# Expert matmuls of a macaron block on one core: PSUM banks by stage, halves in turn, new turns of the engines, and semaphores raised by a drain of PE

## Chip, core and metric

The kernel runs on one core of one Trainium2 chip. The metric is the device time of one execution in microseconds, lower is better. Before the change three runs gave 1378.17, 1379.91 and 1382.4 us.

## What is computed

x has 32 sequences of 256 tokens with 128 channels (8192 tokens), all f32. The block is a mixture of experts, a windowed attention, and the same mixture of experts again:

```python
x = x + 0.5 * moe(layernorm(x))
x = x + attention(layernorm(x))
x = x + 0.5 * moe(layernorm(x))

def moe(x):        # x [8192, 128], E = 8, H = 512, K = 2
    scores = softmax(x @ Wg + bg)
    topk_probs, topk_idx = top_k(scores, 2)
    h = gelu(einsum('nd,edh->enh', x, W1) + b1)      # exact gelu
    eo = einsum('enh,ehd->end', h, W2) + b2
    return sum over the 2 chosen experts of topk_probs * eo

def attention(x):  # 16 heads of 8 channels; token s sees tokens s-8 .. s
    scores = q . k_window / 0.56, softmax, times v_window, @ Wo
```

## The kernel before

**Data.** The tokens are in 4 groups of 2048, held in SBUF (`x_sb`); a group has 128 partitions by J = 16 tokens. Two groups make a part. For each use f of the experts (f = 0, 1) and each part, every token is routed to its two experts: its row, split into a high and a low f16 half (`hl`), is scattered to a DRAM array sorted by expert (`x_sorted`). Each part is then worked off in 39 tiles of 256 rows of one expert, 156 tiles in all. Their results are scattered back to `y_pairs` and later loaded (`y_in`) and added to x with their gates (combine).

**One tile.** SP loads the tile transposed (`xsT`). PE's `up` (L801) makes h^T in four blocks c of 128 by 256, each of 3 matmuls (high by high, high by low, low by high); two blocks fill one PSUM bank, which is one half u of the tile. ACT applies gelu (L650) into `h_f` and rounds it to f16 (L656), DVE makes the low half (L1195). PE's `down` (L813) adds, for each half of 128 rows, 4 blocks by 3 matmuls of 128 columns (L823) and one matmul for the bias of 64 rows (L825) into `y_bank`. DVE copies y (L1202), POOL scatters it with two indirect DMAs (L508). On PE `down` of a tile stands behind `up` of the next. Semaphores: `h_done` is raised by the last matmul of each half of `up`, `y_done` by the last matmul of `down`; PE waits for `h_gelu` before it writes an h bank again and for `y_ready` before it writes the y bank again.

**Banks.** Of the eight PSUM banks, experts use 0 and 1 for h (`H_BANKS = 2`) and 3 for y; 2 and 4 are for the transposes and the q, k, v projections ahead of attention (`prep_bank`), 5 for routing, 6 and 7 for attention (`score_bank`).

**Attention of a group**, on PE and DVE in turns: DVE multiplies keys (L994) and PE adds channels with ident as the weight (L729); DVE takes the scores, subtracts the maximum (L1022, L1024), ACT takes the exponential, DVE multiplies by values (L1034), PE adds over the window (L742), transposes and projects (L752, L759), DVE adds to x (L1062). Some of the channel sums are done on DVE (L1003).

**Order.** Each engine runs four streams: r (routing), e (experts), a (attention), p (combine, statistics and projections ahead of attention). `take_turns` draws them in the order of a table written out by hand, one letter for each turn: `PE_ORDER`, `DVE_ORDER`, `ACT_ORDER`; `POOL_ORDER` has s (a burst of scattered rows, L491) and y (a tile's scatter), `SP_ORDER` has t (a tile's loads) and y (loads and stores of results). A routed group is scattered in 4 quarters; from group 2 on (q counts groups over both uses, 0 to 7) each quarter is two bursts of 4 indirect DMAs, and POOL waits at the end of each burst until it has landed. A tile of a part starts only when both groups of the part are scattered (`rows_sorted` on SP).

**Dependences between stages.** Attention of a group needs its combine, so all tiles of its part. Routing of group q = 4 to 7 needs attention of group 0 to 3.

## Time and profile before

| | |
|---|---|
| median of 3 runs | 1379.91 us |
| the profiled execution, device time | 1387.01 us |
| its span | 1385.2 us |
| PE busy | 1007.1 us (73%) |
| DVE busy | 798.7 us (58%) |
| ACT busy | 672.6 us (49%) |
| POOL busy | 667.5 us (48%) |
| chain that ended last | PE 48%, DVE 18%, POOL 11%, issue 10%, DMA 7%, ACT 6% |

### The profile page before, as it was taken

What the parts mean: (1) busy time and instruction counts of PE and PEld (TensorE: products, weight loads), DVE (VectorE), ACT (ScalarE), POOL (GpSimd) and SP (SyncE); (2) the same over time, 40 slices, a digit from 0 to 9 for tenths busy, and PEclk for the clock granted to TensorE, in tenths of its full rate; (3) what the DMA queues carried; (4) which work ended last, traced back from release to release, by engine and by line L of the source; (5) the groups of instructions that cost most, each with busy time, mean ns of one, the idle gap of its engine ahead of it and who ended that gap; (6) DMA issues with size and microseconds to landing.
All of it is one profiled execution on the core that took longest, in us unless ns stands there. A gap on an engine that the chain in (4) does not pass through costs nothing.

```text
span 1385.2 us, 25796 instructions
## 1 busy us (share of the span) xinstructions
PE 1007.1 (73%) x7729; PEld 743.8 (54%) x7729; DVE 798.7 (58%) x1494; ACT 672.6 (49%) x1425; POOL 667.5 (48%) x595
## 2 busy tenths in 40 slices
PE   2130189993697699999886978977999693399970
PEld 1120077772443488766773447536788572277860
DVE  1213536555658756646997589467965353166645
ACT  3131278884424475447614242207874573177850
POOL 2355535766355253334615500642576565666660
PEclk9999999996598799999987988987999787599995
DMA  8211223332301232112113000121232221265624
GB/s 270 75 44 38 76 50 67 83 84 62 112 28 58 52 65 45 38 33 48 36 45 102 26 0 1 37 75 34 55 76 54 54 65 63 65 171 94 134 57 165
DMA packets 167189, 94.74 MB, mean 68 GB/s; under 512 B 138797, under 2 KB 151642, under 8 KB 166036
## 3 DMA queue, kind: packets, MB, share of 16 engines
q1 hardware_dynamic: 148884, 57.38, 18.4%
q0 software_dynamic: 18176, 35.72, 8.5%
q8 instruction: 72, 1.18, 0.4%
q14 instruction: 57, 0.47, 0.1%
HBM read 25.62 MB, written 50.59 MB: 55 GB/s over the span
## 4 chain that ended last, share of the span: by engine, by line
PE 48%; DVE 18%; POOL 11%; issue 10%; DMA 7%; ACT 6%; SPq 1%; POOLq 0%; ACTq 0%; DVEq 0%
PE bank L823 13%; PE bank L806 11%; PE bank L729 10%; POOL x_sorted L491 8%; PE bank L742 4%; DMA x_sorted<-hl,slots_all 4%; PE bank L825 3%; DVE score L1003 3%; DMA y_in<-y_pairs 3%; PE bank L686 3%; DVE prod L994 2%; ACT xn_r L526 2%; PE bank L715 2%; DVE x_sb L964 2%; POOL y_pairs L508 2%
## 5 line engine op out<-in xcount | busy, mean ns | idle before, releaser
L508 POOL DMA_INDIRECT y_pairs<-y_sb,tile_ids x312 | 366.4, 1174 | 330.4 <-issue 226.7
L491 POOL DMA_INDIRECT x_sorted<-hl,slots_all x256 | 290.9, 1136 | 347.2 <-DVE slots_all L944 195.7
L650 ACT ACTIVATE h_f<-bank,b_cols 128x256 f32<-128x256 f32 x624 | 260.9, 469 | 170.6 <-PE bank L806 152.0
L823 PE MATMUL bank<-w_hl,h_hl 128*128 x3744 | 287.1, 224 | 66.4 <-DVE y_sb L1202 57.6
L1195 DVE TENSOR_TENSOR h_hl<-h_f,h_hl 128x512 f16<-128x512 f32 x312 | 214.1, 689 | 175.2 <-ACT h_hl L656 169.9
L806 PE MATMUL bank<-xsT,w_hl 128*128 128x256 f16 x1872 | 251.4, 284 | 84.8 <-DMA xsT<-x_sorted 76.3
L823 PEld LDWEIGHTS bank<-w_hl,h_hl 128*128 128x128 f16 x3744 | 235.1, 100 | 98.8 <-issue 75.2
L806 PEld LDWEIGHTS bank<-xsT,w_hl 128*128 x1872 | 176.2, 101 | 128.0 <-issue 93.1
L656 ACT CAST h_hl<-h_f 128x512 f16<-128x512 f32 x312 | 192.9, 618 | 9.8
L742 PE MATMUL bank<-prod,ident 128*128 128x256 f32 x576 | 142.5, 403 | 11.3 <-DVE prod L1034 8.1
L729 PE MATMUL bank<-prod,ident 128*128 128x288 f32 x256 | 134.2, 697 | 0.0
L742 PEld LDWEIGHTS bank<-prod,ident 128*128 128x128 f32 x576 | 114.2, 204 | 28.9 <-DVE prod L1034 12.4
L1202 DVE COPY y_sb<-bank 128x256 f32<-128x256 f32 x156 | 65.9, 422 | 103.6 <-PE bank L825 63.7
L892 DVE TENSOR_TENSOR hl<-xn_r,hl 128x1024 f16<-128x1024 f32 x32 | 39.0, 1220 | 139.6 <-ACT hl L565 139.6
L729 PEld LDWEIGHTS bank<-prod,ident 128*128 128x128 f32 x256 | 52.7, 208 | 74.8 <-issue 73.6
L964 DVE SCALAR_TENSOR_TENSOR x_sb<-y_in,gates,x_sb 128x128 f32<-128x128 f32 x256 | 72.5, 347 | 33.4 <-DMA y_in<-y_pairs 32.2
L565 ACT CAST hl<-xn_r 128x1024 f16<-128x1024 f32 x32 | 32.9, 1046 | 117.9 <-DMA x_sorted<-hl,slots_all 117.9
L994 DVE TENSOR_TENSOR prod<-qkv 128x2304 f32<-128x2304 f32 x32 | 81.5, 2551 | 2.6 <-ACT qkv L580 2.2
L691 PE MATMUL bank<-ident,xn_r 128*128 128x128 f32 x128 | 35.4, 370 | 64.5 <-ACT xn_r L526 64.5
L1034 DVE TENSOR_TENSOR prod<-score,qkv 128x2304 f32<-128x2304 f32 x32 | 81.6, 2550 | 0.4
L686 PE MATMUL bank<-wg_sb,xnT_r 128*128 128x8 f32 x256 | 51.8, 312 | 34.8 <-ACT xnT_r L557 34.8
L686 PEld LDWEIGHTS bank<-wg_sb,xnT_r 128*128 128x128 f32 x256 | 49.8, 270 | 48.7 <-ACT xnT_r L557 46.7
(130 smaller groups left out, 842.2 us busy)
## 6 DMA issues: line engine op xcount, KB each, us to landing
y_in<-y_pairs SPq DMA_DIRECT2D x32, 512.0 KB, 5.0
y_pairs<-y_sb,tile_ids POOLq DMA_INDIRECT x312
x_sorted<-no_rows SPq DMA_DIRECT2D x32, 144.0 KB, 2.2
x_sb<-in_L_attn_x SPq DMA_DIRECT2D x4, 1024.0 KB, 6.4
x_sorted<-hl,slots_all POOLq DMA_INDIRECT x256, 2.3
out<-x_sb SPq DMA_DIRECT2D x4, 1024.0 KB, 4.6
xsT<-x_sorted SPq DMA_TRANSPOSE x156
tile_ids<-x_sorted SPq DMA_DIRECT2D x156, 1.0 KB
```

The lines of the kernel that those rows point to most:

```text
L491: pool.indirect_dma_start(out=x_sorted[p], out_offset=bass.IndirectOffsetOnAxis(ap=slots_all[:, at:at + 1], axis=0), in_=hl[:, c % 2, i // ...
L508: pool.indirect_dma_start(out=y_pairs, out_offset=bass.IndirectOffsetOnAxis(ap=tile_ids[:, t.n % IDS, i, :].bitcast(U32), axis=0), in_=y_s ...
L650: ins = act.activation(h_f[:, u % H_BANKS, c % 2, :], bank[u % H_BANKS][:, (c % 2) * 256:(c % 2 + 1) * 256], ACT.Gelu, bias=b1_cols[:, bas ...
L656: act.copy(h_hl[:, t.par, 0, 2 * b:2 * b + 2, :], h_f[:, u % H_BANKS]).then_inc(h_hi, 1)
L686: ins = pe.matmul(logit_bank[:, at:at + E], xnT_r[:, (i - 1) % 2, j, :], wg_sb[:], start=True, stop=True)
L729: ins = pe.matmul(score_bank[c % 2][:, 0:JH * W * HEADS], ident[:], products[:, :, d], start=(d == 0), stop=(d == DK - 1))
L742: ins = pe.matmul(score_bank[c % 2][:, 0:JH * D].rearrange("p (j d) -> p j d", d=D), ident[:], prod[:, c % 2, :, w, :], start=(w == 0), st ...
L806: ins = pe.matmul(dst, w_flat[:, bass.ds((e * HC + c) * (2 * P) + ws * P, P)], xsT[:, t.ring, s], start=(n == 0), stop=(n == 2))
L823: pe.matmul(y_bank[:, half, :], h_hl[:, t.par, hs, c, mine], w_flat[:, bass.ds(at + ws * D, D)], start=(c == 0 and hs == ws == 0), stop=False)
L964: ins = dve.scalar_tensor_tensor(out=xt(g * J + j), in0=y_in[:, j % (J // 2), k, :], scalar=gates[:, at:at + 1], in1=xt(g * J + j), op0=AL ...
L994: ins = dve.tensor_tensor(prod[:, prod_of[c]], q_ap.to_broadcast([P, JH, W, D]), windows(lo, D), ALU.mult)
L1195: dve.tensor_tensor(h_hl[:, t.par, 1, 2 * b:2 * b + 2, :], h_f[:, u % H_BANKS], h_hl[:, t.par, 0, 2 * b:2 * b + 2, :], ALU.subtract).then_ ...
```

## The change

1. **Banks by stage.** Tiles of the first part of use 0 and of the last part of use 1 are `alone` (no attention runs beside them): their h halves take turns over banks 0, 1, 2 and 6 and their y over 3 and 7. All other tiles keep banks 0, 1 and 3. `Banks` notes for each use which earlier use of the bank must have been read. `h_f` has 3 buffers in place of 2 (the memory was there).
2. **Halves in turn.** In `down` one bias matmul of 256 columns (bias broadcast over both halves) stands first and begins the accumulation; then for each block c the four matmuls with the high weights go over both halves, then the two with the low weights.
3. **Semaphores by a drain.** `h_done` and `y_done` are raised by `pe.drain(...)` behind the matmuls, not by the matmul: three drains a tile.
4. **New turns** in all five tables (their first lines stand here, the rest is left out).

```diff
 PE_ORDER = (
-    "rrrrrrrrrrrrrrrrrrrrreeerreereeereeereereeeeeereeerereeeeeeeeeereeeeeeeeeeeeeeeeeeeeeeeeeeeeeeeeeeeeeeeeeeeeee"
+    "rrrrrrrrrrrrrrrrrrrrreeeeeeeeeeeeeeeeeeeeeeeeeeeeeeeeeeeeeeeeeeeeeeeeeeeeeeeeeeeeeeeeeeeeeeeeeeeeeeeeeeeeeeeee"
...
 POOL_ORDER = (
-    "ssssssssyyyyyyysyyyyyyyyysyyyyyyyyyyysyyyyyyyyyyyysyssssssssssssyyyyyyyyyyyyyyyyyyyyyyyyyyyyyyyyyyyyyyyssssssss"
+    "ssssssssyyyyyyyyyyyyyyyyyyyyyyyyyyyyyyyyyyyyyyyssssssssssssssssyyyyyyyyyyyyyyysyyyyysyyyyyysyyyyyyysyyyyyyssss"
...
+        self.alone = f == p == 0 or f == 1 and p == len(PARTS) - 1
+
+class Banks:
+    def __init__(self, shared, alone):
+        self.rings, self.uses, self.turns, self.last = (shared, alone), [], [0, 0], {}
+
+    def use(self, alone):
+        ring = self.rings[alone]
+        bank = ring[self.turns[alone] % len(ring)]
+        self.turns[alone] += 1
+        n = len(self.uses)
+        self.uses.append((bank, self.last.get(bank, 0)))
+        self.last[bank] = n + 1
...
-        H_BANKS = 2
-        y_bank = bank[3][:, 0:2 * D].rearrange("p (i d) -> p i d", i=2)
+        H_RING = 3
+        h_banks, y_banks = Banks((0, 1), (0, 1, 2, 6)), Banks((3,), (3, 7))
+        for t in ALL_TILES:
+            for b in range(2):
+                h_banks.use(t.alone)
+            y_banks.use(t.alone)
...
                     for c in range(HC):
                         u = 2 * t.n + c // 2
-                        if c % 2 == 0 and u >= H_BANKS:
-                            pe.wait_ge(h_gelu, u - (H_BANKS - 1))
-                        dst = bank[u % H_BANKS][:, (c % 2) * 256:(c % 2 + 1) * 256]
+                        into, read = h_banks.uses[u]
+                        if c % 2 == 0 and read:
+                            pe.wait_ge(h_gelu, read)
+                        dst = bank[into][:, (c % 2) * 256:(c % 2 + 1) * 256]
...
                         if c % 2:
-                            ins.then_inc(h_done, 1)
+                            pe.drain(fusable=False).then_inc(h_done, 1)
                             yield
 
                 def down(t, e):
 
-                    if t.n >= 1:
-                        pe.wait_ge(y_ready, t.n)
-                    for half in range(2):
-                        mine = slice(half * P, (half + 1) * P)
-                        for c in range(HC):
-                            if half == 0 and c % 2 == 0:
-                                pe.wait_ge(h_split, 2 * t.n + (c // 2 + 1))
-                            at = (e * HC + (c + E * HC)) * (2 * D)
-                            for hs, ws in ((0, 0), (0, 1), (1, 0)):
-                                pe.matmul(y_bank[:, half, :], h_hl[:, t.par, hs, c, mine],
-                                          w_flat[:, bass.ds(at + ws * D, D)], start=(c == 0 and hs == ws == 0), stop=False)
-                        ins = pe.matmul(y_bank[:, half, :], ones_b2[:], b2_hl[:, bass.ds(e * D, D)],
-                                        start=False, stop=True)
-                        if half == 0:
+                    into, read = y_bank(t), y_banks.uses[t.n][1]
+                    if read:
+                        pe.wait_ge(y_ready, read)
+                    pe.matmul(into, ones_b2[:], b2_hl[:, bass.ds(e * D, D)].rearrange("k (o d) -> k o d", o=1)
+                              .to_broadcast([2 * B2_LO, 2, D]), start=True, stop=False)
+                    for c in range(HC):
+                        if c % 2 == 0:
+                            pe.wait_ge(h_split, 2 * t.n + (c // 2 + 1))
+                        at = (e * HC + (c + E * HC)) * (2 * D)
+                        for ws in range(2):
+                            for half in range(2):
+                                mine = slice(half * P, (half + 1) * P)
+                                for hs in range(2 - ws):
+                                    ins = pe.matmul(into[:, half, :], h_hl[:, t.par, hs, c, mine],
+                                                    w_flat[:, bass.ds(at + ws * D, D)], start=False,
+                                                    stop=(c == HC - 1 and ws == half == 1))
+                        if c == 1:
                             yield
-                    ins.then_inc(y_done, 1)
+                    pe.drain(fusable=False).then_inc(y_done, 1)
                     yield
```

**PE, `down` of one tile in the first stretch of tiles.** Before (ISA rows set an address; L823 are the blocks, L825 the bias):

```order
L823 ISA
L823 MATMUL bank<-w_hl,h_hl 128x128 x2
L825 ISA
L825 MATMUL bank<-b_hl,ones_b 128x128
L823 MATMUL bank<-w_hl,h_hl 128x128 x12
L825 MATMUL bank<-b_hl,ones_b 128x128
L806 ISA
```

Now (L842 is the bias, L852 the blocks; drains are not among these rows):

```order
L842 ISA
L842 MATMUL bank<-b_hl,ones_b 128x256
L852 ISA
L852 MATMUL bank<-w_hl,h_hl 128x128 x4
L852 ISA
L852 MATMUL bank<-w_hl,h_hl 128x128 x2
L852 ISA
L852 MATMUL bank<-w_hl,h_hl 128x128 x4
```

One bias matmul went, the other moved to the front and is twice as wide, and the second half's 12 matmuls without address arithmetic are now spread over all blocks.

**POOL, from the first scatter to that of the second use** (rows scattered in multiples of 4 are bursts, results 2 a tile). Before:

```order
L491 DMA x_sorted<-hl,slots_all 36864x288 x64
L508 DMA y_pairs<-y_sb,tile_ids 16384x128 x14
L491 DMA x_sorted<-hl,slots_all 36864x288 x4
L508 DMA y_pairs<-y_sb,tile_ids 16384x128 x18
L491 DMA x_sorted<-hl,slots_all 36864x288 x4
L508 DMA y_pairs<-y_sb,tile_ids 16384x128 x22
L491 DMA x_sorted<-hl,slots_all 36864x288 x4
L508 DMA y_pairs<-y_sb,tile_ids 16384x128 x22
L491 DMA x_sorted<-hl,slots_all 36864x288 x4
L508 DMA y_pairs<-y_sb,tile_ids 16384x128 x2
L491 DMA x_sorted<-hl,slots_all 36864x288 x48
L508 DMA y_pairs<-y_sb,tile_ids 16384x128 x78
```

Now:

```order
L515 DMA x_sorted<-hl,slots_all 36864x288 x64
L532 DMA y_pairs<-y_sb,tile_ids 16384x128 x78
L515 DMA x_sorted<-hl,slots_all 36864x288 x64
L532 DMA y_pairs<-y_sb,tile_ids 16384x128 x30
L515 DMA x_sorted<-hl,slots_all 36864x288 x4
L532 DMA y_pairs<-y_sb,tile_ids 16384x128 x10
L515 DMA x_sorted<-hl,slots_all 36864x288 x4
```

All 16 bursts of groups 2 and 3 now stand behind the first 39 tiles (12 did), and bursts of group 4 stand among the tiles of the second part.

**DVE, ahead of the first tile of the second part.** Before, from the plan's last row (L1148) on:

```order
L1148 CAST tile_expert<-xn_r 1x39
L994 TENSOR_TENSOR prod<-qkv 128x2304
L1003 TENSOR_REDUCE score<-prod 128x288
L1043 TENSOR_REDUCE ssum<-score 128x128
L1046 RECIPROCAL sinv<-ssum 128x128
L1034 TENSOR_TENSOR prod<-score,qkv 128x2304
L1053 TENSOR_TENSOR o_sb<-bank,sinv 128x256
L994 TENSOR_TENSOR prod<-qkv 128x2304
L1003 TENSOR_REDUCE score<-prod 128x288
L1022 TENSOR_REDUCE smax<-score 128x128
L1024 TENSOR_TENSOR score<-score,smax 128x1152
L1195 TENSOR_TENSOR h_hl<-h_f,h_hl 128x512
```

Now, the end of what stands there (L1223 is the tile, the lines above are attention of group 1):

```order
L1039 TENSOR_TENSOR score<-bank,window_mask 128x288
L1050 TENSOR_REDUCE smax<-score 128x128
L1052 TENSOR_TENSOR score<-score,smax 128x1152
L1022 TENSOR_TENSOR prod<-qkv 128x2304
L1031 TENSOR_REDUCE score<-prod 128x288
L1022 TENSOR_TENSOR prod<-qkv 128x2304
L1031 TENSOR_REDUCE score<-prod 128x288
L1223 TENSOR_TENSOR h_hl<-h_f,h_hl 128x512 x3
```

Of the operations of 2304 columns 14 stood ahead of the first tile, all of group 0; now 28 do: all 20 of group 0 and 8 of group 1. On PE the same move puts all of attention 0 and the channel sums of group 1 ahead of tile 39, leaves windows of group 1 among tiles 39 to 77, and puts windows of group 2 and all of attention 3 among tiles 78 to 104.

## Rows read from the trace of the kernel before

**Rows 1.** Busy time by stretch: start:end, length, PE, PEld, DVE, ACT, POOL, clock, DMA, GB/s
```profile
0.00:168.00 168.00, 27.71 (x132) 20.89 (x133) 53.07 (x149) 37.44 (x64) 81.64 (x91) 1.00 0.33 102
168.00:324.00 156.00, 144.20 (x1547) 117.22 (x1547) 78.46 (x147) 125.23 (x265) 89.39 (x86) 0.99 0.33 67
324.00:469.00 145.00, 90.08 (x275) 48.64 (x275) 98.53 (x205) 51.51 (x115) 64.64 (x57) 0.73 0.23 69
469.00:693.00 224.00, 215.10 (x1794) 162.88 (x1795) 140.39 (x185) 133.90 (x289) 101.67 (x78) 0.98 0.22 44
693.00:931.00 238.00, 197.55 (x694) 123.24 (x692) 172.08 (x296) 60.81 (x145) 81.50 (x64) 0.87 0.13 40
931.00:1154.00 223.00, 195.92 (x1782) 160.43 (x1782) 143.10 (x246) 151.51 (x313) 125.23 (x107) 0.90 0.26 56
1154.00:1200.00 46.00, 0.00 (x0) 0.00 (x0) 7.89 (x22) 2.38 (x3) 26.11 (x28) 0.55 0.23 71
1200.00:1343.00 143.00, 136.59 (x1508) 110.52 (x1508) 87.09 (x184) 109.80 (x234) 95.40 (x85) 0.97 0.51 111
1343.00:1385.20 42.20, 0.00 (x0) 0.00 (x0) 18.05 (x64) 0.00 (x0) 1.97 (x2) 0.54 0.44 149
```

**Rows 2.** Timeline of PE, one tile in the first stretch: start us, us, what
```profile
245.51 1.49 PE L806 MATMUL bank<-xsT,w_hl 128*128 128x256 f16 x12
...
246.83 0.94 PE L823 MATMUL bank<-w_hl,h_hl 128*128 x12
247.70 0.23 PE L825 MATMUL bank<-b_hl,ones_b 64*128 x1
247.86 0.84 PE L823 MATMUL bank<-w_hl,h_hl 128*128 x12
248.64 0.23 PE L825 MATMUL bank<-b_hl,ones_b 64*128 x1
248.80 0.28 PE L806 MATMUL bank<-xsT,w_hl 128*128 128x256 f16 x1
```

**Rows 3.** Groups of ACT's instructions: busy us, mean ns | idle before
```profile
L650 ACT ACTIVATE h_f<-bank,b_cols 128x256 f32<-128x256 f32 x624 | 260.9, 469 | 170.6 <-PE bank L806 152.0 <-DVE h_hl L1195 17.9 <-issue 0.3
L656 ACT CAST h_hl<-h_f 128x512 f16<-128x512 f32 x312 | 192.9, 618 | 9.8
```

**Rows 4.** Timelines of POOL and PE around the bursts of group 7
```profile
1138.90 0.96 POOL L491 DMA_INDIRECT x_sorted<-hl,slots_all  x1 [0.30 <-issue]
...
1146.12 0.96 POOL L491 DMA_INDIRECT x_sorted<-hl,slots_all  x1 [2.17 <-DMA x_sorted<-hl,slots_all]
...
1195.94 0.99 POOL L508 DMA_INDIRECT y_pairs<-y_sb,tile_ids  x1 [2.32 <-DMA x_sorted<-hl,slots_all]
...
1203.41 2.74 PE L806 MATMUL bank<-xsT,w_hl 128*128 128x256 f16 x12
```

**Rows 5.** Timeline of PE, one half of up alone
```profile
464.22 0.82 PE L806 MATMUL bank<-xsT,w_hl 128*128 128x256 f16 x6
```

**Rows 6.** Timelines around two handings over between PE and DVE
```profile
245.62 0.42 DVE L1202 COPY y_sb<-bank 128x256 f32<-128x256 f32 x1 [0.19 <-PE bank L825]
...
263.69 0.42 DVE L1202 COPY y_sb<-bank 128x256 f32<-128x256 f32 x1 [2.08 <-DMA y_pairs<-y_sb,tile_ids]
...
264.27 0.49 PE L823 MATMUL bank<-w_hl,h_hl 128*128 x4 [1.09 <-DVE y_sb L1202]
```

**Rows 7.** The chain that ended last: channel sums and a run of window sums
```profile
389.56 33.18 PE bank L729 x64
...
538.62 7.79 PE bank L742 x36
```

**Rows 8.** Groups of DVE's instructions: multiplying the keys
```profile
L994 DVE TENSOR_TENSOR prod<-qkv 128x2304 f32<-128x2304 f32 x32 | 81.5, 2551 | 2.6 <-ACT qkv L580 2.2
```

**Rows 9.** Timeline of POOL: the first burst of group 3
```profile
385.54 3.27 POOL L491 DMA_INDIRECT x_sorted<-hl,slots_all  x1 [20.75 <-DVE slots_all L944]
```

More of the change, by code:

```diff
@@ L76 @@
 DVE_ORDER = (
-    "rrrrrrrrrrrrrrrrrrrrrrrrrrrrrrreeeeeeeeeeeeeeeeerreereereerereereeeeeeeeeeeeeeeeeeeeeeeeeeeeeeeeeeeeeeeeeeeeee"
-    "eeeeeeeeeeeeeeeeeeeeeeeeeeeeeeeeeeeeeeeeeeeererrrrpppppprpprrprprrraapaapaaprapaaaaaaarraaaaaaaaeaeeeaaeeaaeee"
-    "aeeeeeeeeeeeeeeeeeeeeaeeeeeeeeeeeeeeeeeeeaaaaeeaaaaeaaaaaeeaaaeereerreeeeeeeeeaeeeaaaeeeeeeeeeaeeeaeeeeeeeeeee"
-    "aeaeeaeeaeaeeeaeeeaeeeaeeeaeeeaeeeaeaaaaapaaaarararaaaaararpraaaaarpapappaarppppprppapaaarraaraaaaaaaaaaaaaaaa"
-    "arraaaaararaaraaarraaaaaaaraaaaaaaraaraaraararaaeaeeeeaeeaeeaeeaeeeaeaeeeaeeaeeereerreareeeraeaeeeaaeerereeaee"
-    "eaeeeeeeeeeeeeeeeeeeeeeeeeeeereaaeeeaaaaaaeeaaearaaeeaarreereeeeeeeeeeeeeererereeerereerreeeeeeeeeeeeerrreeeee"
-    "eeeeeeeeeeeepeeepeeeepeeepeeeeeeeepeeepeeeeeeeeeeeeeeeeeeeeeeeeeeeeeeeeeeeeeeepeeepeeeeeeeeeeeeeeeeeeeeeeeeeee"
+    "rrrrrrrrrrrrrrrrrrrrrrrrrrrrrrreeeeeeeeeeeeeeeeeeeeeeeeeeeeeeeeeeeeeeeeeeeeeeeeeeeeeeeeeeeeeeeeeeeeeeeeeeeeeee"
+    "eeeeeeeeeeeeeeeeeeeeeeeeeeeeeeeeeeeeeepprpprpprppprrpprpprapaaaraaarrraraaaaaaaaaaaararaaraaaaararaaraaaraaaaa"
+    "araaaaaarraaraararaaaaaaeeeeeeeeaaeeeeaeeeaeeaeeeaaaeeeaeeeeaeaaeeeeeeeeeeeeerreereereereareeraeeeaeeeeaaaeeee"
+    "eaaeeeeaeeeeraeeeeeeeeeeaaeeeeeeeeaaeeaeeeeeeeeaeeeeeeeeeaeeeeeeeeeraearrrppppppppprrrprprpraarppaaaaraaaarara"
+    "aaaaaaeeaaeaeaeaeeeaaaaaeaeeeaaaaaaaaaaaeeaaaeaarraraaeeaeaaaaaeeaeeeaeeeaeeeaeeeaeeeaeeeearrreeereereaeereere"
+    "aaeeeaeeeaeeeeaeaaeeaaaeaearaaaaeeeaaaeaaeeaearaaeeaereerereeeeeeeeeeeeeerreeereeereeereerereeeeeeeeeeeerrreee"
+    "eeeeeeeeeeeepeeeepeeeeepeeepeeeeeeeeeeeeeeeeeeeeepeeeepeeepeeeeepeeeeeeeeeeeeeeeeeeeeeeeeeeeeeeeeeeeeeeeeeeeee"
     "eeeeeeeeeeeeepppppppp"
@@ L646, in experts @@
                         act.wait_ge(h_done, u + 1)
-                        if u >= H_BANKS:
-                            act.wait_ge(h_split, u - (H_BANKS - 1))
+                        if u >= H_RING:
+                            act.wait_ge(h_split, u - (H_RING - 1))
                         for c in (2 * b, 2 * b + 1):
-                            ins = act.activation(h_f[:, u % H_BANKS, c % 2, :], bank[u % H_BANKS][:, (c % 2) * 256:(c % 2 + 1) * 256],
+                            ins = act.activation(h_f[:, u % H_RING, c % 2, :], bank[h_banks.uses[u][0]][:, (c % 2) * 256:(c % 2 + 1) * 256],
                                                  ACT.Gelu, bias=b1_cols[:, bass.ds(e * HC + c, 1)], scale=1.0 / WS)
@@ L656, in experts @@
                         act.copy(h_hl[:, t.par, 0, 2 * b:2 * b + 2, :],
-                                 h_f[:, u % H_BANKS]).then_inc(h_hi, 1)
+                                 h_f[:, u % H_RING]).then_inc(h_hi, 1)
                         yield
@@ L1194, in split_h @@
                     dve.wait_ge(h_hi, u + 1)
-                    dve.tensor_tensor(h_hl[:, t.par, 1, 2 * b:2 * b + 2, :], h_f[:, u % H_BANKS],
+                    dve.tensor_tensor(h_hl[:, t.par, 1, 2 * b:2 * b + 2, :], h_f[:, u % H_RING],
                                       h_hl[:, t.par, 0, 2 * b:2 * b + 2, :], ALU.subtract).then_inc(h_split, 1)
```

33 lines of the change are left out of this document (17 added, 16 removed).

## The prediction

> **What bounds the kernel now.** I read the busy time by stretch first, then one tile's timeline, then the queues between the stretches. [rows 1] cuts the span where the expert tiles begin and end. The program is nine stretches: routing of groups 0 and 1 (0 to 168 us), tiles 0 to 38 (to 324), a gap (to 469), tiles 39 to 77 mixed with attention (to 693), a gap (to 931), tiles 78 to 116 mixed with attention (to 1154), a gap (to 1200), tiles 117 to 155 (to 1343), the last combine (to 1385.2). In the two stretches of tiles alone PE is busy 144 of 156 us and 137 of 143; in the mixed ones 215 of 224 and 196 of 223; in the first and second gap PE works 90 of 145 and 198 of 238 and DVE 99 and 172. So PE sets the pace wherever tiles run, and a chain through DVE, ACT, PE and POOL sets the gaps.
>
> [rows 2] is one tile in the first stretch of tiles alone. Its 12 up matmuls (256 columns) start at 245.51 and the down matmuls at 246.83, 1.32 us later, so about 0.109 us each; the down part lasts until the next tile's first up matmul at 248.80, 1.97 us. A tile takes 3.3 us at most. ACT needs, by [rows 3], 2 x (2 x 0.469 + 0.618) = 3.1 us for it (a little less, since the two gelus overlap): close behind PE. POOL scatters a group in 8 bursts; by [rows 4] a burst takes 1146.12 - 1138.90 = 7.2 us, and from the first burst of group 7 to the first up matmul of the next part (1203.41) it is 64.5 us.
>
> **The drains.** A matmul's semaphore costs PE nothing now: the 12 up matmuls in [rows 2] carry one in the middle and take (1.49 - 0.28) / 11 = 0.11 us apart, and six that end with one in [rows 5] (0.82 - 0.28) / 5 = 0.11 us. The Trainium skill (TensorE: Matmul & The Clock Gate, "The cost: per-tile semaphore tail") has about 26 ns for each increment; by that, taking three off each tile would give back 12 us in all. The rows show none of it, and the sum has none.
>
> The change puts 3 drains in each tile: behind each half of up, and behind down. I take it that a drain holds PE's sequencer until the last matmul is out, and that nothing behind it is issued. The last matmul of a half ends 0.273 us after its start (1.49 less 11 x 0.11) where the next one would start after 0.109. So a half of up takes 5 x 0.109 + 0.273 = 0.82 us and then a restart R. For R the trace has no row of its own. From below: 0, if the next matmul starts where the last ended. From above: the way to another engine and back, by [rows 6] 0.19 us from PE's end to DVE's copy plus 0.16 us from DVE's end (263.69 + 0.42) to PE's matmul at 264.27, so 0.35. The nearest row is the second half of that way, PE waking at a wait; a drain has in addition to see its own engine's end and to raise the semaphore. I take 0.23.
>
> The Trainium skill (PSUM — Partial Sum Buffer, "Engine vs sequencer instructions") speaks against this edit: put the increment on the matmul itself, since a drain waits for the engine to go fully idle. By that rule every drain is a bubble, which is what I forecast; if a drain waited for the issue alone, the sum would be that of the first rival.
>
> **Down.** Before, each bias matmul (64 rows) costs a gap of 0.15 us ahead of it (the last of 12 starts at 246.83 + 0.94 - 0.22 = 247.55, the bias at 247.70) and 0.16 behind it, twice a tile [rows 2]. Now one bias matmul of 256 columns stands first, behind a drain, so the gap ahead of it is inside R; behind it I take 0.109 + 0.10 = 0.21. Then 24 matmuls at 0.056 (half 1 in [rows 2]: (0.84 - 0.22) / 11), of which the second half was at that pace and the first was not (0.94 with address arithmetic between them). Down becomes 0.21 + 23 x 0.056 + 0.22 = 1.72, then R.
>
> **A tile** on PE: 2 x 0.82 + 1.72 + 3R = 3.36 + 3R = **4.05 us** (3.36 to 4.4), against 3.2 to 3.3. Without the drains it would be 1.32 + 0.10 + 0.21 + 1.34 = 2.97, and ACT's 3.05 would then set it. More banks, the third h_f buffer and the later y wait I cost at nothing: they remove waits of PE on ACT and DVE, and at 4.05 us ACT (3.1) and DVE are never late. Were the drains free they would be needed.
>
> **The turns.** What moves between stretches, counted in turns of the tables, with PE's pieces from [rows 7] (channel sums of a group 33.2 us, 36 window matmuls 7.8, so 31 a group) and DVE's large operations at 2.55 us [rows 8]:
>
> - 0 to 168: unchanged.
> - Tiles 0 to 38: routing of group 2 is no longer among them. 39 x 4.05 + 2 = 160 (was 156): +4.
> - First gap. Before, group 3's first burst is at 385.5, 61.5 us into it [rows 9]. Now DVE does, ahead of those slots, 17 large operations of attention 0 (44 us), its maxima, sums and small steps (17), waits some 18 us on channel sums, and does what is left of group 2's routing (13): 61.5 + 92 = 154. Group 2's bursts fit in that time. Then 65 us as in [rows 4]: 219 (was 145): **+74**.
> - Tiles 39 to 77: PE has 39 x 4.05 = 158, windows of group 1 with projections 36, routing 7: 201, and 5% of waits: 212 (was 224): -12.
> - Second gap: of attention, PE has only the channel sums of group 2 left in it. Combine and statistics and routing of group 5 put its slots at 50 us (12 + 5 for a combine and statistics, twice in part, the rest routing), the bursts and the first load take 65, a late quarter 5: 120 (was 238): **-118**.
> - Tiles 78 to 116: up to tile 111, behind which group 7's bursts stand, PE has 34 x 4.05 = 138, windows of group 2 and all of group 3 with projections 107, projections to q, k, v 7, routing twice 19: 271, and 6%: 288, 5 for the last scatter. Then 65 to the next part. 358 (was 223 + 46 = 269): **+89**.
> - Tiles 117 to 155: 160 (was 143): +17. Last combine: unchanged.
>
> Sum: 4 + 74 - 12 - 118 + 89 + 17 = +54 us on a span of 1385.2. The execution took 1387.0, and its 1441 stand 0.5% above what the median does (1379.9 against 1387.0): **1434 us**. A tile lies on the path in 39 + 39 + 34 + 39 = 151 cases, so 0.1 us of R is 45 us. That is why the drains decide the sign: they cost 151 x 1.0 = 151 us of this sum.
>
> **Rivals.**
> 1. *The drains are nearly free* (faster). If R is small or the sequencer goes on behind a drain, the tile is 3.05 and the time 1434 - 151 = **1283 us**. It turns at 54 / 151 = 0.36 us less a tile, T = 3.69, R = 0.11. For it: no drain of PE among matmuls is in the trace, and 0.11 is above my lower bound. Against: the woken matmul in [rows 6] alone took 0.16. R between 0.05 and 0.11 gives 1350 to 1380. Chance 0.19.
> 2. *Cost and gain meet*, within 4 us of 1380: T near 3.7, or a middle that is 50 us shorter than my sum. Chance 0.04.
> 3. *The gaps throttle PE.* A stretch at the lower granted clock (1.2 GHz) runs 12 up matmuls in 2.74 us instead of 1.49 [rows 4 and 2], so some 2.6 us a tile; over a third of the 151 tiles 130 us, 1560 us. Against: in the first stretch of [rows 1] PE is busy 28 of 168 us and the granted clock is 1.00; it fell to 0.55 where PE did nothing (1154 to 1200) and to 0.73 in the first gap, with waits of many us. Chance 0.05.
> 4. *The first gap is longer and the mixed stretches dearer than counted*: DVE's chain of attention 0 ends late, or tiles wait for it. 30 to 50 us more, 1465 to 1485. It is within my forecast's side. Chance 0.17, and 0.55 for the forecast near 1434.
>
> So slower 0.77, same (within 0.3%, what a measurement can tell) 0.04, faster 0.19. The range takes in R from 0.10 to 0.35 and 30 us either way of the middle: 1370 to 1500.
>
> **What would show it.** Right: in the stretches of tiles alone the tiles come every 3.9 to 4.2 us, an up half shows 6 matmuls and then a gap of 0.35 to 0.45 us from start to start, PE's wait on DVE's y copy is gone, the second gap is near 120 us and the first near 220. Wrong on the drains: matmul starts behind a drain 0.2 us after the last. Wrong on the turns: a first gap near 150, or a stretch of tiles 78 to 116 below 260 up to group 7's bursts. The forecast as a whole falls if the tile takes under 3.7 us.

## Result and the profile after

The changed kernel takes 1485.83 us (median of 8 runs, 1481.73 to 1488.78) against 1379.22 us for the kernel before (8 runs on the same chip, 1375.31 to 1382.4): ratio 1.0775, 95% interval 1.0756 to 1.0795. It is slower, by 7.7% where 4.0% was forecast. The profiled execution took 1481.8 us, its span is 1480.1 us. One run further down, the kernel before with drains, was profiled in a slower state of the chip (1618.56 us, against 1594.03 to 1603.32 for its other four executions), so none of its stretches are used.

Busy time by stretch of the kernel after, cut where the first matmul of `up` of tiles 0, 39, 78 and 117 and the last of each run of tiles stand; the columns are those of [rows 1]:

```profile
0.00:168.10 168.10, 27.72 (x131) 20.89 (x131) 53.07 (x149) 37.44 (x64) 81.64 (x91) 1.00 0.33 102
168.10:337.50 169.40, 133.34 (x1441) 93.58 (x1442) 66.58 (x116) 112.76 (x240) 74.43 (x75) 1.00 0.28 56
337.50:567.20 229.70, 174.98 (x584) 105.91 (x580) 154.15 (x289) 67.99 (x161) 87.49 (x68) 0.81 0.14 45
567.20:780.40 213.20, 181.66 (x1694) 133.37 (x1695) 125.31 (x182) 136.64 (x280) 110.96 (x91) 0.98 0.24 51
780.40:904.60 124.20, 73.64 (x223) 38.39 (x220) 83.94 (x198) 43.10 (x103) 59.64 (x51) 0.73 0.23 73
904.60:1223.00 318.40, 281.48 (x2062) 201.08 (x2063) 200.36 (x298) 168.14 (x345) 133.50 (x109) 0.95 0.18 40
1223.00:1267.40 44.40, 0.37 (x7) 0.19 (x4) 7.35 (x20) 1.04 (x1) 24.79 (x27) 0.54 0.23 71
1267.40:1436.80 169.40, 132.88 (x1439) 93.48 (x1440) 83.93 (x181) 109.82 (x234) 83.30 (x83) 0.99 0.43 94
```

In the first stretch of tiles PE was busy 144 of 156 us in [rows 1] and is now busy 133 of 169: 1441 matmuls (1547 before, with the routing of group 2 among them), each as long as before, with 36 us of holes between them. The granted clock is 1.00 there, so the clock is not the reason. Summed over the program PE's busy time has not moved (1006 us against 1007), the span has grown by 95.

The timeline of PE shows the holes. Start us, us, what, and in brackets the idle time ahead and what ended it:

```profile
249.28 0.82 PE L831 MATMUL bank<-xsT,w_hl 128*128 128x256 f16 x6 [0.34 <-issue]
250.34 0.83 PE L831 MATMUL bank<-xsT,w_hl 128*128 128x256 f16 x6 [0.24 <-issue]
251.39 0.28 PE L842 MATMUL bank<-b_hl,ones_b 64*128 x1 [0.22 <-issue]
251.60 1.51 PE L852 MATMUL bank<-w_hl,h_hl 128*128 x24
253.85 0.83 PE L831 MATMUL bank<-xsT,w_hl 128*128 128x256 f16 x6 [0.73 <-issue]
```

The run of 12 up matmuls of [rows 2] is now cut in two. Behind each drain PE stands idle and is released by nothing but its own issue: 0.24 us in the middle of `up`, 0.22 ahead of `down`, 0.34 ahead of the next `up`, and 0.73 ahead of every fourth. From up to up a tile is 4.19 us (245.09 to 249.28, the row ahead of these) or 4.57 (249.28 to 253.85). The timeline has no row for a drain: it shows only idle time that ends in "issue", which sums up in the waits of PE (in total us, times, longest):

```profile
PE bank L831 <- DMA xsT<-x_sorted: 126.8, 4, 56.1
PE bank L831 <- issue: 92.5, 265, 1.2
...
PE bank L842 <- issue: 28.8, 122, 0.4
```

Neither issue row is there before, where PE's third largest wait was DVE's copy of y, 57.6 us in 13 waits (46.6 of it one wait in a gap). That is now 3.2 us.

The trace does hold the drains, as instructions of PE's sequencer (the part of PE that takes instructions and hands them to the array). These are, by line, the drains of `up` and of `down`, a wait for `h_gelu`, and the load of the next four tiles' expert numbers into registers; the three durations are the shortest, the median and the longest in ns:

```profile
L834 PEldq DRAIN  x312: 268/438/4438, 168.6 to 1432.7; - x156
L857 PEldq DRAIN  x156: 428/633/2130, 175.2 to 1436.8; - x156
L828 PEldq EVENT_SEMAPHORE  x154: 51/51/51, 175.8 to 1431.1; - x154
L380 PEldq TENSOR_LOAD <-tile_expert x40: 328/333/776, 153.4 to 1421.8; - x40
```

One by one, in the first stretch, a drain ends 0.02 us after the modelled end of the last matmul ahead of it, and only then comes what stands behind it. In the middle of `up` that is an address: the drain lasts from 249.75 to 250.12, the address from 250.22 to 250.28, and the matmul starts at 250.34. Behind `down` a wait that is already met stands there too; it lasts 0.05 us and adds 0.11 to the hole, which makes 0.34. Ahead of every fourth tile the load stands there as well and adds 0.39, which makes 0.73.

The two moved gaps can be read at POOL. First scatter of group 3, and of group 5:

```profile
496.19 2.78 POOL L515 DMA_INDIRECT x_sorted<-hl,slots_all  x1 [47.64 <-DVE slots_all L972]
...
832.90 3.24 POOL L515 DMA_INDIRECT x_sorted<-hl,slots_all  x1 [19.47 <-DVE slots_all L972]
```

The slots of group 3 are ready 159 us into the first gap (61.5 us in [rows 9]), those of group 5 52 us into the second; the next tile starts 71 and 72 us behind.

### The profile page after: what moved, and what is told of

It reads as the page before. It is cut to its first block and busy times, and to the rows that moved or that the text cites. A ratio compares the mean times of both kernels' runs of the same rounds, so it can differ in the third digit from the quotient of the medians.

```text
span 1480.1 us, 25795 instructions
## 1 busy us (share of the span) xinstructions
PE 1006.5 (68%) x7573; PEld 687.1 (46%) x7573; DVE 793.2 (54%) x1494; ACT 676.9 (46%) x1427; POOL 659.3 (45%) x595
## 5 line engine op out<-in xcount | busy, mean ns | idle before, releaser
L532 POOL DMA_INDIRECT y_pairs<-y_sb,tile_ids x312 | 343.7, 1101 | 456.5 <-issue 380.6
L515 POOL DMA_INDIRECT x_sorted<-hl,slots_all x256 | 305.5, 1193 | 324.8 <-DVE slots_all L972 176.4
L831 PE MATMUL bank<-xsT,w_hl 128*128 128x256 f16 x1872 | 267.5, 280 | 224.8 <-DMA xsT<-x_sorted 126.8
L1223 DVE TENSOR_TENSOR h_hl<-h_f,h_hl 128x512 f16<-128x512 f32 x312 | 213.0, 686 | 199.0 <-ACT h_hl L680 198.4
L831 PEld LDWEIGHTS bank<-xsT,w_hl 128*128 x1872 | 156.2, 99 | 316.9 <-issue 290.1
L852 PE MATMUL bank<-w_hl,h_hl 128*128 x3744 | 242.7, 221 | 0.1
L852 PEld LDWEIGHTS bank<-w_hl,h_hl 128*128 128x128 f16 x3744 | 214.0, 99 | 20.4 <-issue 0.9
L992 DVE SCALAR_TENSOR_TENSOR x_sb<-y_in,gates,x_sb 128x128 f32<-128x128 f32 x256 | 72.4, 347 | 36.9 <-DMA y_in<-y_pairs 35.7
L604 ACT COPY qkv<-bank 128x384 f32<-128x384 f32 (+1 forms) x96 | 41.0, 444 | 93.0 <-PE bank L739 57.5
L710 PE MATMUL bank<-wg_sb,xnT_r 128*128 128x8 f32 x256 | 54.4, 322 | 39.8 <-ACT xnT_r L581 38.7
```

The costliest lines, as they stand in the source:

```text
L515: pool.indirect_dma_start(out=x_sorted[p], out_offset=bass.IndirectOffsetOnAxis(ap=slots_all[:, at:at + 1], axis=0), in_=hl[:, c % 2, i // ...
L532: pool.indirect_dma_start(out=y_pairs, out_offset=bass.IndirectOffsetOnAxis(ap=tile_ids[:, t.n % IDS, i, :].bitcast(U32), axis=0), in_=y_s ...
L710: ins = pe.matmul(logit_bank[:, at:at + E], xnT_r[:, (i - 1) % 2, j, :], wg_sb[:], start=True, stop=True)
L831: ins = pe.matmul(dst, w_flat[:, bass.ds((e * HC + c) * (2 * P) + ws * P, P)], xsT[:, t.ring, s], start=(n == 0), stop=(n == 2))
L852: ins = pe.matmul(into[:, half, :], h_hl[:, t.par, hs, c, mine], w_flat[:, bass.ds(at + ws * D, D)], start=False, stop=(c == HC - 1 and ws ...
L992: ins = dve.scalar_tensor_tensor(out=xt(g * J + j), in0=y_in[:, j % (J // 2), k, :], scalar=gates[:, at:at + 1], in1=xt(g * J + j), op0=AL ...
```

## Experiments

All ratios are to the kernel before, timed on the same chip in the same rounds. In the table, stretches run from the first up matmul of tile 0, 39, 78 and 117 to the last matmul of their 39 tiles, gaps lie between them; all from the profiled executions. "Up to up" is the median distance of two tiles in the first stretch.

| kernel | us | ratio, 95% | tiles 0-38 | gap | 39-77 | gap | 78-116 | gap | 117-155 | up to up |
|---|---|---|---|---|---|---|---|---|---|---|
| before | 1379.2 | 1 | 155.7 | 135.0 | 221.9 | 250.5 | 272.1 | 0.2 | 138.7 | 3.26 |
| after | 1485.8 | 1.0775 | 169.4 | 229.7 | 213.2 | 124.2 | 318.4 | 44.4 | 169.4 | 4.22 |
| after, no drains | 1342.4 | 0.9726 (0.9698-0.9754) | 120.0 | 231.2 | 177.4 | 128.9 | 290.9 | 47.2 | 137.9 | 2.97 |
| no drains, old banks | 1344.6 | 0.975 (0.9715-0.9784) | 121.5 | 230.9 | 177.5 | 129.3 | 287.9 | 47.2 | 136.4 | 2.97 |
| no drains, old turns | 1362.1 | 0.9873 (0.9843-0.9904) | 153.8 | 135.7 | 210.3 | 249.5 | 264.1 | 0.1 | 131.1 | 2.97 |
| before, new down | 1366.9 | 0.9904 (0.9872-0.9935) | 154.5 | 136.5 | 211.9 | 251.8 | 268.9 | 0.1 | 135.4 | 2.97 |
| before, new turns | 1384.4 | 1.0028 (1.0012-1.0045) | 131.0 | 230.4 | 195.2 | 124.5 | 301.7 | 45.6 | 143.7 | 3.23 |
| after, down's drain alone | 1396.0 | 1.0125 (1.0088-1.0161) | 142.9 | 229.7 | 187.7 | 125.3 | 302.3 | 46.3 | 148.2 | 3.49 |
| after, up's drains alone | 1410.3 | 1.0222 (1.0187-1.0258) | 149.6 | 229.1 | 194.0 | 125.0 | 298.7 | 45.4 | 153.3 | 3.70 |
| after, early load | 1475.6 | 1.0698 (1.0653-1.0743) | 167.4 | 229.9 | 211.2 | 124.6 | 310.5 | 45.4 | 171.3 | 4.20 |
| after, bare drains | 1478.2 | 1.0722 (1.0678-1.0766) | 168.4 | 229.7 | 210.6 | 124.9 | 315.5 | 45.4 | 170.8 | 4.17 |
| after, double drains | 1515.4 | 1.0975 (1.0939-1.1011) | 180.0 | 229.7 | 221.9 | 125.8 | 322.8 | 42.4 | 180.7 | 4.44 |
| after, old down | 1583.1 | 1.1449 (1.1391-1.1506) | 197.7 | 228.5 | 239.2 | 124.7 | 338.8 | 37.3 | 205.7 | 4.94 |
| before, with drains | 1600.7 | 1.161 (1.1582-1.1639) | - | - | - | - | - | - | - | - |

A first, small reading of the table: the gaps do not care about the drains (229 to 231 us and 124 to 129 us in every row with the new turns). The drains are paid where tiles run.

### The drains taken away

```diff
-                            pe.drain(fusable=False).then_inc(h_done, 1)
+                            ins.then_inc(h_done, 1)
...
-                    pe.drain(fusable=False).then_inc(y_done, 1)
+                    ins.then_inc(y_done, 1)
```

> The changed kernel with both semaphores back on the last matmul and no drain. Theory (each drain is a bubble on PE's array, and tiles are PE's): a tile alone falls from 4.33 us (mean of both stretches of the changed kernel) to 3.05 to 3.15, the 151 tiles on the path give back 180 to 190 us, time 1290 to 1310. Rival (the new turns lost the time, by a first gap of 230 us and a stretch of 363 us from tile 78 to tile 117): these two stay as long, the tiles give back under 50 us, time above 1430.

1342.38 us: the sign of the whole change turns on the drains. They cost 143.4 us; the rival is out. But the forecast of this run was too low by 32 us at least. The first stretch is what was expected: the holes are gone and a tile takes 2.97 us.

```profile
248.13 1.51 PE L852 MATMUL bank<-w_hl,h_hl 128*128 x24
249.48 1.47 PE L831 MATMUL bank<-xsT,w_hl 128*128 128x256 f16 x12
250.89 0.28 PE L842 MATMUL bank<-b_hl,ones_b 64*128 x1
251.10 1.51 PE L852 MATMUL bank<-w_hl,h_hl 128*128 x24
```

The hole is not all that a drain takes. With no drain the next matmul starts 0.16 us before the modelled end of the one ahead of it (0.109 us after its start, where it lasts 0.273), and behind a drain this overlap is lost as well. From start to start the second half of `up` comes 1.06 us behind the first with drains and 0.65 without, `down` 1.05 and 0.75 us behind that, the next tile 2.07 and 1.56 us behind that. So the three drains cost 0.41, 0.30 and 0.50 us, together 1.21, of which 0.80 are holes.

The last stretch, with the same tiles, takes 138 and not 120. There, beside the tiles, DVE adds loaded results to x (L992). Timelines of DVE, ACT and PE of this run:

```profile
1180.06 0.69 DVE L1223 TENSOR_TENSOR h_hl<-h_f,h_hl 128x512 f16<-128x512 f32 x1 [0.27 <-ACT h_hl L680]
1186.98 2.31 DVE L992 SCALAR_TENSOR_TENSOR x_sb<-y_in,gates,x_sb 128x128 f32<-128x128 f32 x8 [6.23 <-DMA y_in<-y_pairs]
...
1190.08 0.84 ACT L674 ACTIVATE h_f<-bank,b_cols 128x256 f32<-128x256 f32 x2 [5.51 <-DVE h_hl L1223]
...
1190.05 2.74 PE L852 MATMUL bank<-w_hl,h_hl 128*128 x24 [6.24 <-DVE h_hl L1223]
...
1192.58 2.77 PE L831 MATMUL bank<-xsT,w_hl 128*128 128x256 f16 x12
```

DVE has reached its turn of the combine before the load of `y_in` has landed, and stands 6.2 us; the tiles' low halves are queued behind it, so ACT and PE stand too, and PE's next 37 matmuls run at the lower level of its clock (12 up matmuls in 2.77 us and not 1.47). With tiles of 4.2 us the same turn comes 22 us into the stretch and not 17, and the load has all but landed; DVE in the changed kernel:

```profile
1289.68 2.32 DVE L992 SCALAR_TENSOR_TENSOR x_sb<-y_in,gates,x_sb 128x128 f32<-128x128 f32 x8 [0.64 <-DMA y_in<-y_pairs]
```

 So part of what the drains take is time that would go to other waits: by stretch of tiles they cost 49, 36, 28 and 32 us, and only the first is close to 39 times the growth of a tile (1.25 us).

### The drains added to the kernel before

> The kernel before with the three drains a tile and nothing else. Theory: a tile alone grows from 3.25 to about 4.5 us (each drain: 0.16 us until the last matmul ends, 0.22 to 0.34 restart), all 78 tiles alone and most of the 78 mixed ones pay it: 1379 + 100 + 50 to 80 = 1530 to 1560. Rival (the drains are hidden in waits PE has anyway): under 1430.

The reverse edit, the three drains alone on the old `down`, old banks and old turns. 1600.72 us, ratio 1.161 (1.1582 to 1.1639): 221 us, more than expected. A fixed price per drain does not explain this, as the same three drains are worth 143 us in the changed kernel. The run with the old `down` behind drains takes it up.

### The new down alone, the new turns alone

> The kernel before with the new order of down alone (one wide bias matmul first, halves in turn), semaphores on the matmul. Theory: down falls from 1.9 to about 1.65 us; where tiles are PE's (some 110 of 156) that is 25 to 30 us: 1350 to 1357. Rival (ACT at 2.9 to 3.1 us a tile takes over at once): a gain under 12 us, 1367 to 1379.

> New turns and a third h_f buffer (the new turns need it), with the banks and the down of before and semaphores on the matmul. Theory (first gap 220 to 230, second 120 to 125, tiles at 3.25): 1434 - 151 x 0.8 = 1313, with waits up to 1335. Rival (the turns trade one gap for the other): 1370 to 1390.

The kernel before with the new order inside `down` takes 1366.94 us, the lower edge of the rival's span; with the new turns (and the third `h_f` buffer) 1384.42, also the rival's. Each alone is worth little, 12 us and -5 us (1379.36 us before, in these rounds). With the new `down` the tile falls from 3.26 to 2.97 us, yet tiles 0 to 38 stay at 154.5 us. PE's waits in that stretch, without the first load, of the kernel before with the new down:

```profile
PE bank L816 <- DVE y_sb L1204: 9.9, 4, 4.7
PE bank L686 <- ACT xnT_r L557: 4.9, 1, 4.9
PE bank L806 <- ACT h_f L650: 3.5, 5, 1.2
```

(before: 3.0, 4.9 and 1.7 us.) Old turns have group 2's routing between these tiles, DVE and ACT are late for it, and what PE gains it waits. The new turns take that routing out: 131 us, and then the new `down` can show.

### Banks and turns without drains

```diff
-        h_banks, y_banks = Banks((0, 1), (0, 1, 2, 6)), Banks((3,), (3, 7))
+        h_banks, y_banks = Banks((0, 1), (0, 1)), Banks((3,), (3,))
```

(on the kernel without drains; and, in another run, the tables of before.)

> The changed kernel without drains and with the banks of before in all stages: 0 and 1 for up, 3 for down. Theory (banks cost or give nothing in the stretches of tiles alone, where the change gives no more banks than before; in the mixed stretches two banks for up are as few as before, and the waits of PE on ScalarE's gelu read return there): tiles 39 to 116 longer by 0 to 15 us, the kernel 1342 to 1357 us against 1342 us with the new banks. Rival (the four banks of the mixed stages are what lets the new turns fit at all): over 1365 us.

> The changed kernel without drains and with the turns of before; the new halves and the new banks stay. Theory (more banks cost and give nothing where the order does not use them, as in the stretches of tiles alone): the time of the kernel before with the new halves alone, 1367 us, 1362 to 1370 us; the new turns are then worth 25 us beside the new halves, though 0 or less (1384 against 1379 us) with the old ones. Rival (in the mixed stretches of the old turns the banks of up are what PE waits for): 1345 to 1360 us.

Old banks: 1344.63 us against 1342.38, intervals that overlap, so no difference that can be measured. (The expectation says that the change gives the stretches of tiles alone no more banks and the mixed ones four. It is the other way round; the measured rows are flat in both kinds.) Old turns: 1362.06 us, which is the new `down`'s 1366.94 within the intervals. Two comparisons of one edit each then give the interaction: new `down` on new turns and old banks 1384.42 to 1344.63, 40 us; on old turns 12. New turns on the new `down` 1362.06 to 1342.38, 20 us; on the old one -5.

### One drain, two drains

> The changed kernel with a drain behind down alone; the two halves of up raise their semaphore by the matmul. Theory (every drain costs its own bubble, a third each of the 143 us that taking all three away gave back, plus the register load of every fourth tile, which stands behind the drain of down): the tile alone 3.3 to 3.45 us, the kernel 1385 to 1405 us. Rival 1 (down's drain is nearly free, since ScalarE's 3.05 us per tile would bound PE's 2.97 anyway): tile under 3.2 us, under 1370 us. Rival 2 (down's drain is the dear one, as address arithmetic of the next half stands behind it): tile over 3.6 us, over 1420 us.

> The changed kernel with the two drains of up alone; down raises its semaphore by the matmul. Theory (the costs of the drains add up: all three together 143 us, the one of down alone 54 us): 1342 + 89 = 1431 us, 1424 to 1438 us, and no gap of 0.73 us into every fourth tile, as no drain stands ahead of the register load. Rival (they don't add: the first drain takes ScalarE's slack and the later ones cost full, or the other way): over 1445 us or under 1420 us.

Down's drain alone costs 53.7 us (1396.04), within the theory; the two of up 67.9 us (1410.25), under what adding up would give: the lower side of the rival. 53.7 + 67.9 = 122, and all three cost 143. In the first stretch, where nothing else waits, they add up: 22.9 + 29.6 = 52.5 against 49.4; the 3 us too many are in the main the register load, which each of the two runs pays and the changed kernel pays once. In the other three stretches they are 32.0 + 39.8 = 72 against 95. There the first drain partly takes the place of a wait that the kernel without drains has, and the last one costs full. That reading rests on the sums and on the wait shown above; not every such wait was followed.

One part of the expectation for the drains of up fell. No drain stands ahead of the register load there, and yet `down` and what follows it take 0.17 to 0.42 us longer ahead of most fourth tiles of the first stretch (median 0.22). With no drain at all the median is 0.00. So it is not the drain of `down` alone that uncovers the load: behind the drains of up the sequencer has not got far enough ahead of the matmuls to hide it.

The run with down's drain alone has one hole a tile, 0.34 us, and a tile of 3.57 us in this place. It has 0.73 us ahead of every fourth tile, as in the changed kernel. Its waits name ACT, the gelu that released the bank, but 0.34 us is what the hole was with "issue" behind it:

```profile
247.55 1.57 PE L831 MATMUL bank<-xsT,w_hl 128*128 128x256 f16 x12 [0.34 <-ACT h_f L674]
...
254.99 1.26 PE L831 MATMUL bank<-xsT,w_hl 128*128 128x256 f16 x10 [0.73 <-ACT h_f L674]
```

### The bubble or the later semaphore

```diff
-                            pe.drain(fusable=False).then_inc(h_done, 1)
+                            ins.then_inc(h_done, 1)
+                            pe.drain(fusable=False)
```

(the same behind `down`.)

> The changed kernel with its three drains per tile kept, but with each semaphore raised by the last matmul again and the drain bare behind it: the bubble on PE stays, only the raising moves back to the matmul. Theory (what costs is that PE's next matmul starts 0.22 to 0.34 us after the modelled end of the one before, and the register load of every fourth tile beside it, whoever raises the semaphore): the tile stays at 4.2 us, 1478 to 1490 us. Rival (the later raising delays ScalarE and, through it, PE): ScalarE gets each half some 0.1 to 0.2 us earlier, the waits of PE in the mixed stretches shrink, under 1470 us.

1478.17 us. PE's bubble alone costs 136 of the 143 us, the raising by the drain 7.7 (0.5%; the intervals of the two ratios overlap, 1.0756 to 1.0795 and 1.0678 to 1.0766, so these 7.7 us are at the edge of what the runs can tell). The holes are the same to 0.02 us, though the matmul has raised the semaphore:

```profile
249.10 0.83 PE L831 MATMUL bank<-xsT,w_hl 128*128 128x256 f16 x6 [0.33 <-issue]
250.16 0.83 PE L831 MATMUL bank<-xsT,w_hl 128*128 128x256 f16 x6 [0.22 <-issue]
251.19 0.28 PE L843 MATMUL bank<-b_hl,ones_b 64*128 x1 [0.21 <-issue]
```

### What stands in the 0.73 us

```diff
                         if c == 1:
                             yield
+                        if c == 2 and ahead:
+                            ahead()
                     pe.drain(fusable=False).then_inc(y_done, 1)
```

(`ahead` loads the experts of the next four tiles into registers, which the changed kernel does behind this drain.)

> The changed kernel with all three drains, but the register load of the next four tiles' experts is issued ahead of the last quarter of down, so ahead of the drain and not behind it. Theory (the start-to-start gap of 0.73 us into every fourth tile, beside 0.34 us into the others, is that load standing unhidden behind the drain): all gaps into up become 0.34 us, mean tile 4.33 to 4.23 us, some 35 loads by 0.39 us or 14 us less: 1469 to 1476 us. Rival (the load costs the sequencer the same wherever it stands, because the address arithmetic is what runs late): 1482 to 1490 us, and a gap of about 0.4 us inside down instead.

1475.63 us, 10 us less, as the theory has it (14 were expected; the ratio's interval, 1.0653 to 1.0743, lies below the changed kernel's). The hole ahead of the fourth tile is now 0.34 like the others, but the matmuls of `down`, which has the load in it, take 1.71 us and not 1.51:

```profile
250.87 1.71 PE L852 MATMUL bank<-w_hl,h_hl 128*128 x24
252.92 0.83 PE L831 MATMUL bank<-xsT,w_hl 128*128 128x256 f16 x6 [0.34 <-issue]
```

Over the first stretch the load still costs 0.11 to 0.20 us where it now stands (once 0.66, median 0.15) in place of 0.39. The rival has that much of the truth: the sequencer has not got its lead back by then. Without drains the load costs nothing where it stands: in the first stretch all but one of the tiles with it are within 0.05 us of the others (the load of that one lasted 0.77 us and not 0.33).

### A second drain behind each

> The changed kernel with every drain of PE written twice in a row, the second raising the semaphore. Theory (a drain costs because PE's sequencer stops until the running matmuls are out, and then has to start again; a second one finds PE empty and costs only its own issue, 0.03 to 0.1 us): 3 x 151 such drains are 14 to 45 us, 1500 to 1531 us, and each gap grows by that much. Rival (a drain costs a fixed price of some 0.3 us wherever it stands): 453 x 0.3 = 136 us more, 1610 to 1630 us.

1515.37 us: 29.5 us for 468 more drains, 0.06 each. The holes grow from 0.34, 0.24 and 0.22 to

```profile
250.95 0.83 PE L831 MATMUL bank<-xsT,w_hl 128*128 128x256 f16 x6 [0.42 <-issue]
252.09 0.83 PE L831 MATMUL bank<-xsT,w_hl 128*128 128x256 f16 x6 [0.31 <-issue]
253.21 0.28 PE L843 MATMUL bank<-b_hl,ones_b 64*128 x1 [0.30 <-issue]
```

so 0.07 or 0.08 each in tiles alone; in the trace the second drain ends 0.07 us after the first. The rival, 0.3 us for any drain, is out: a drain is dear because running matmuls stand ahead of it, and nearly free where PE is already empty.

### The old down behind drains

> The changed kernel with all drains, turns and banks, but with the down of before (one half of its bank after the other, so that each address of the weights is worked out twice as often, and the bias of b2 added in each half). Theory (behind a drain PE's sequencer has to catch up on addresses, and the matmuls of down's first half wait for it; the new order needs half as many addresses and hides that): tile alone 5.0 us as in the kernel before with drains, 0.8 us or 120 us more than the changed kernel, 1590 to 1612 us. Rival (the new order is worth with drains what it is worth without, 42 us beside the new turns): tile 4.5 us, 1520 to 1535 us.

The changed kernel with `down` of before (the lines marked - in the diff of the change), its three drains kept: 1583.07 us, 97 us more than the changed kernel. Without drains, on the same turns, the old `down` costs 40 us more than the new one. Neither figure of the expectation is hit, but it is much nearer to the theory. One tile:

```profile
248.46 0.86 PE L831 MATMUL bank<-xsT,w_hl 128*128 128x256 f16 x6 [0.24 <-issue]
249.66 1.23 PE L849 MATMUL bank<-w_hl,h_hl 128*128 x12 [0.34 <-issue]
250.82 0.23 PE L851 MATMUL bank<-b_hl,ones_b 64*128 x1
250.98 0.84 PE L849 MATMUL bank<-w_hl,h_hl 128*128 x12
251.76 0.23 PE L851 MATMUL bank<-b_hl,ones_b 64*128 x1
252.33 0.83 PE L831 MATMUL bank<-xsT,w_hl 128*128 128x256 f16 x6 [0.35 <-issue]
```

The two halves of `down` are the same 12 matmuls. The first, with an address of the weights worked out between them, takes 1.23 us; the second, which uses them again, 0.84. With no drain ahead the first took 0.94 [rows 2]. The hole ahead of `down` is 0.34 where the new order has 0.22. That is 0.29 + 0.12 = 0.41 us of the 0.72 us by which this tile is longer (4.94 against 4.22); nearly all of the rest is the 0.29 that the new order saves without drains (3.26 against 2.97).

The sequencer's own rows say what the two are. The addresses are as many in either order, 8 a tile, against what the expectation says. Here they are in the old order and in the new:

```profile
L849 PEldq FUSED_REGOPS  x1248: 46/53/60, 173.4 to 1538.6; - x179
L852 PEldq FUSED_REGOPS  x1248: 46/53/60, 173.7 to 1436.6; - x179
```

In the old order all 8 stand among the first 12 matmuls. In the tile above they start at 249.68, 249.81, 249.94, 250.07 and so on, one every 0.12 to 0.14 us (once 0.17, with a wait), each 0.02 us after a matmul has started, and the matmul that needs it starts 0.06 us after its end: PE goes at the pace of its addresses. In the new order the same 8 are spread over 24 matmuls, which take 1.51 us as without drains. The 0.12 is no address but a wait: the old order has two waits ahead of its first matmul, and one of them is an instruction of its own (0.05 us, x154), while the new order has one there. So a drain costs more than its hole: with matmuls running the sequencer works ahead of them, and behind a drain it has no lead.

The same rows give the drains a price on the old `down`: 199 us on the new turns (1384.42 to 1583.07, with the banks changed too, which are worth nothing that the runs can tell), 221 on the old. So of the 78 us that the drains cost more on the kernel before, 55 are its `down`. The other 23 belong to its turns, and why is open.

## The prediction, point by point

The forecast was 1434 us with 1370 to 1500, and slower at 0.77. The sign, its reason and the range held. So did the step that they rest on, that nothing behind a drain is issued until the last matmul is out: each drain in the trace ends 0.02 us after the modelled end of that matmul. The size did not: the profiled span was to grow by 54 us and grew by 95. Another 11 us are the step from profile to median: it took the median 0.5% below the profiled execution, as before, and of the changed kernel it is 0.3% above it (1485.83 against 1481.8).

- **A tile** was mis-sized, and it is the largest part. Forecast 4.05 us, 3.36 + 3R with R = 0.23. `down` of 1.72 us is what the timeline shows (0.21 + 1.51), a half of `up` 0.83. R is 0.24, 0.22 and 0.34, 0.27 on average: 3.38 + 0.80 = 4.18. What makes the third R longer is the wait of its own behind the drain of `down`. The term that the sum lacked is the register load of every fourth tile, which the drains uncover: 0.39 us there, 0.10 a tile. The first and the last stretch took 169.4 us each where 160 was forecast: 19 of the 41 us by which the span was missed (95 - 54).
- **What to see of a drain** was put at 0.35 to 0.45 us from start to start. That did not fit the sum's own R: 0.273 + 0.23 is 0.50. Measured are 0.51 to 0.52 (from 249.28, six matmuls 0.11 apart, to 250.34).
- **The drains as the reason of the sign**: 151 us forecast, 143.4 measured, and that they are so near is luck: two misses cancel. A tile grew by 1.25 us and not by 1.0, but only in the first stretch does all of it reach the end. The time without drains was put at 1283 us and is 1342: the first stretch came out (121 forecast, 120 measured), the last was 17 us longer than its forecast with tiles of 3.05 us, since DVE stands at a load there; the gaps and the mixed stretches make up most of the rest.
- **Where the sign turns** was put at a tile of 3.69 us. With one drain it is 3.49 us and the kernel is 1.2% slower than before already. The turning point was worked out from the ledger of the stretches, which was 20 us short in its middle part.
- **The turns.** First gap: slots at 159 us (154 forecast), then 71 (65): 230 against 219. Second gap 124 against 120, tiles 39 to 77 213 against 212, tiles 78 to the first of 117 363 against 358. Together 21 us too low. The 6 us in the mixed stretches are less than what 73 tiles mis-sized by 0.13 us or more would add, so something else there was counted too dear; it was not followed. The 65 us from slots to tile came from group 7, whose 32 scatters take 0.95 to 1.22 us each on POOL; in the first gap 7 of the 32 take 2.2 to 3.4 us, for which the cause is open. The forecast had the turns as a gain where they are not: run alone they are 0.3% slower than before.
- **Banks, third h_f buffer, later y wait** at nothing: no run takes them out beside the drains, but PE hardly waits for ACT and DVE there (5.4 and 3.2 us). The sentence that they would be needed without drains fell for the banks: they are worth 2 us of 1342, less than the runs can tell. The third buffer was not taken out by itself. ACT's 3.05 us does not set the tile either; it is 2.97.
- **Rival 1**, drains nearly free, is out. It priced the time without them 59 us too low. **Rival 3**, a throttled clock, did not come: 1.00 and 0.99 in the stretches of tiles alone. **Rival 4**, 1465 to 1485 us, has the time just above its upper end, but its mechanism (first gap and mixed stretches) holds half of the 41 us; the other half is the tile.
- **The pages.** The Trainium skill (PSUM — Partial Sum Buffer, "Engine vs sequencer instructions") says that a drain waits for the engine to go fully idle, and the trace agrees: at every drain of the first stretch the drain ends 0.02 us after the modelled end of the last matmul, and PE's next one starts 0.22 to 0.34 us after it, or 0.73 us and more where the register load stands between them. The prediction takes the rule there to speak against this edit for its cost. The rule is one of correctness: the increment belongs on the matmul and not on a nop behind it, and a drain is what the page names for a barrier by itself. That the drain costs time is what the runs show, and the bare drain shows that it is the idling, and hardly the place of the increment. The price of an increment on a matmul does not show: in the kernel without drains, 12 matmuls of `up` with an increment in the middle and one at the end take (1.47 - 0.28) / 11 = 0.108 us each. The 26 ns for each increment that the Trainium skill gives (TensorE: Matmul & The Clock Gate, "The cost: per-tile semaphore tail") are not seen here.

The kernel without drains, 1342.38 us or 2.7% under the one before, beats both. None of the other runs beat it; the one with the old banks, 1344.63 us, can't be told from it.

## What to carry to other kernels

Raise a semaphore from the matmul itself, and look for idle time of PE that ends in "issue": a drain costs its hole (0.22 to 0.34 us here), the overlap of one matmul with the next (0.16 us from start to start between like matmuls of `up`), and all that the sequencer did under cover of running matmuls, which is register loads, addresses and waits that are already met. If a drain must stay, put as little as possible behind it. Price an edit by stretch, once with and once without the waits that it uncovers: the same three drains cost 49 us in 39 tiles that wait for nothing else and 28 to 36 us in those that do. When a change has parts, undo them one at a time on both sides: the new order inside `down` is worth 12 us on the old turns and 40 on the new, and 97 with the drains.
